# Cross-attention on one Trainium2 core: exponentials split in SBUF and turned by DMA transposes, weighted sum two units behind the scores

### What does this kernel compute?

```python
q = (x @ Wq).reshape(b, n, HEADS, DIM_HEAD)          # n = 64 latents, DIM_HEAD = 64
k = (context @ Wk).reshape(b, m, HEADS, DIM_HEAD)    # m = 1601
v = (context @ Wv).reshape(b, m, HEADS, DIM_HEAD)
sim = jnp.einsum('bihd,bjhd->bhij', q, k) * SCALE
attn = jax.nn.softmax(sim, axis=-1)
out = jnp.einsum('bhij,bjhd->bihd', attn, v).reshape(b, n, HEADS * DIM_HEAD)
return out @ Wout + bout
```

### What was edited?

The exponential of a unit is split into head and rest before it is turned, from one f32 buffer in SBUF: ScalarE copies the head in two halves, VectorE subtracts the rest in two halves. The SP queue turns the two f16 arrays with one DMA transpose each, from `hl` (double buffered, in the space of A) into one of two buffers `pts`. TensorE no longer transposes exponentials. The weighted sum of unit u-2 is issued behind the scores of unit u, and the turn of the result of unit u-3 behind that. Maximum, exponential and release of the scores' banks go by halves (columns 0 to 1023, and 1024 to 1600). ScalarE takes over one scaling and two small copies from VectorE. Context loads are issued from the same queue between the transposes, and a GpSimd memset clears the pad columns of `hl`. Most removed lines, which stand above, are left out of the diff.

```diff
@@ -73,11 +73,11 @@
         A = sb("A", 8 * T)
         CX = sb("CX", 2 * 3 * 1602, F16)
         CR = sb("CR", 2 * KT * 386, F16)
+        PT = sb("PT", 2 * KT * P, F16)
+        Pr = sb("Pr", KT * P + 1602)
         raw0 = sb("raw0", 1602)
         raw1 = sb("raw1", 1602)
         rawR = sb("rawR", KT * CD)
-        Pr = sb("Pr", 2 * 1602)
-        PT = sb("PT", 2 * KT * P, F16)
         On = sb("On", CD)
         WVO = sb("WVO", 4096)
         WQK = sb("WQK", 4096)
...
@@ -281,18 +282,29 @@
...
+        def load_columns(sp, L, b):
+
+            if isinstance(b, int) and b == 0 and L.g0:
+                sp.wait_ge(L0.prep, SPLITS * (B - 1) + 2)
+            elif not isinstance(b, int) or b > 0:
+                sp.wait_ge(L.prep, SPLITS * (b - 1) + 2)
+            bs = bass.ds(b, 1) if not isinstance(b, int) else slice(b, b + 1)
+            sp.dma_start(raw0[:, 0:NK], a["ctxT"][bs, 0:C0, :].rearrange("o c n -> (o c) n")).then_inc(L.raw, 16)
+            for lo in (0, C1):
+                sp.dma_start(raw1[lo:lo + C1, 0:NK], a["ctxT"][bs, C0:CD, :].rearrange("o c n -> (o c) n"))\
+                    .then_inc(L.raw, 16)
+
+        def load_rows(sp, L, b):
+
+            if isinstance(b, int) and b == 0 and L.g0:
+                sp.wait_ge(L0.prep, SPLITS * B)
+            elif not isinstance(b, int) or b > 0:
+                sp.wait_ge(L.prep, SPLITS * b)
+            bs = bass.ds(b, 1) if not isinstance(b, int) else slice(b, b + 1)
+            sp.dma_start(rawR[:, 0:(KT - 1) * CD].rearrange("p (t c) -> p t c", c=CD),
+                         a["ctx"][bs, 0:(KT - 1) * P, :].rearrange("o (t p) c -> p (o t) c", p=P)).then_inc(L.rows, 16)
+            sp.dma_start(rawR[0:KL, (KT - 1) * CD:], a["ctx"][bs, (KT - 1) * P:, :].rearrange("o n c -> (o n) c"))\
+                .then_inc(L.rows, 16)
 
...
@@ -305,6 +317,11 @@
             cx, cr = cx_of(par), cr_of(par)
             if n == 0:
                 v.wait_ge(L.raw, 48 * (b + 1))
+                if not isinstance(b, int) or b >= 2:
+                    v.wait_ge(L.scores, 2 * L.np * (b - 1))
+                elif L.g0:
+                    v.wait_ge(L0.scores, 2 * L0.np * (B - 1 + b))
...
-                        scores(pe, L, 0, 0, 0, True, p)
+                    scores(pe, L, 0, 0, 0, 0)
...
                            q_bank(h, c).rearrange("p (b q) -> p b q", b=B)).then_inc(L.wA, 1)
-                if h == L.heads - EARLY[L.g0]:
-                    unit_scalar_exp(s, L, 0, 0)
+            s.wait_ge(L.w, 2 * L.heads)
+            unit_scalar(s, L, 0, 0)
 
...
 
 
         CH = [(0, 512), (512, 512), (1024, 512), (1536, NK - 1536)]
+        HALVES = ((0, 1024), (1024, NK))
         PSf = PS[:, :, :].rearrange("p b n -> p (b n)")
-        scores_ps = PSf[:, 0:NK]
         pv_ps = PS[:, 7, 0:2 * CD + 1]
...
-        def scores(pe, L, b, u, par, first, n):
...
+        def scores(pe, L, b, u, par, s_):
+
 
             cx = cx_of(par)
...
+            if isinstance(u, int) and u < L.np:
+                pe.wait_ge(L.wA, 4 * (u + 1))
+                pe.wait_ge(L.wV, 4 * (u + 1))
+            if s_ % L.np == 0:
+                pe.wait_ge(L.prep, SPLITS * b + 2)
+            passes = [(L.qa, 0, 0), (L.qa, 0, 1), (L.qa, 1, 0), (L.qb, 0, 2), (L.qb, 1, 2)]
+            for half, group in enumerate(((0,), (1,), (2, 3))):
+                if not isinstance(u, int) or u > 0:
+                    if half == 0:
+                        pe.wait_ge(L.exp, 2 * u - 1)
+                    if half == 2:
+                        pe.wait_ge(L.exp, 2 * u)
+                for n, (q, hr, c) in enumerate(passes):
+                    for o, w in (CH[g] for g in group):
+                        i = pe.matmul(PSf[:, o:o + w], q[:, u, hr, :], cx[:, c, o:o + w],
+                                      start=(n == 0), stop=(n == 4))
+                if half:
+                    i.then_inc(L.scores, 1)
 
         def turn_result(pe, L, u):
 
-            pe.wait_ge(L.on, u + 1)
+            pe.wait_ge(L.on, 2 * u + 2)
+            if not isinstance(u, int) or u > 0:
+                pe.wait_ge(L.oT, u)
             pe.transpose(PS[:, 4, 0:P], On[:, 0:C0], ident[:, :])
             pe.transpose(PS[0:C1, 4, P:2 * P], On[:, C0:CD], ident[:, :]).then_inc(L.otr, 1)
 
...
+        def attend(pe, L, b, s_):
+
+            u = b * L.np + s_
+            n, cr = s_ // L.np, cr_of((s_ // L.np) % 2)
+            pt = pts[s_ % 2]
+            if s_ % L.np == 0:
+                pe.wait_ge(L.prep, SPLITS * (b + n + 1))
+            pe.wait_ge(L.turned[s_ % 2], 16 * L.np * b + 32 * (s_ // 2 + 1))
+            if not isinstance(u, int) or u > 0:
+                pe.wait_ge(L.on, 2 * u)
+            for t in range(KT):
                 w = min(P, NK - t * P)
                 pe.matmul(pv_ps, pt[0:w, 0, t, :], cr[0:w, t, 0:2 * CD + 1], start=(t == 0), stop=False)
                 i = pe.matmul(pv_ps[:, 0:CD + 1], pt[0:w, 1, t, :], cr[0:w, t, 0:CD + 1],
                               start=False, stop=(t == KT - 1))
-            if k == 3:
-                i.then_inc(L.pv, 1)
...
+
+        def unit_scalar(s, L, u, s_, free=None):
+
+
+            for half, (lo, hi) in enumerate(HALVES):
+                if half == 0:
+                    s.wait_ge(L.mx, 2 * u + 2)
+                if not isinstance(u, int) or u > 0:
+                    s.wait_ge(L.lo, 2 * u - 1 + half)
+                s.activation(Pe[:, lo:hi], PSf[:, lo:hi], ACT.Exp,
+                             bias=nmax[:, s_ % 2:s_ % 2 + 1]).then_inc(L.exp, 1)
+                if half == 0 and free is not None:
+                    s.wait_ge(L.turned[s_ % 2], free)
+                s.wait_ge(L.exp, 2 * u + half + 1)
+                s.copy(hl[:, s_ % 2, 0, lo:hi], Pe[:, lo:hi]).then_inc(L.hi, 1)
+
+        def unit_vector_max(v, L, u, s_, half):
+            lo, hi = HALVES[half]
+            v.wait_ge(L.scores, 2 * u + half + 1)
+            i = v.tensor_reduce(mx2[:, half:half + 1], PSf[:, lo:hi], AXX, ALU.max)
+            if half:
+                i.then_inc(L.mx, 1)
+                v.wait_ge(L.mx, 2 * u + 1)
+                v.tensor_reduce(nmax[:, s_ % 2:s_ % 2 + 1], mx2, AXX, ALU.max, negate=True).then_inc(L.mx, 1)
+
+        def unit_vector_rest(v, L, u, s_, free=None):
+
+            for half, (lo, hi) in enumerate(HALVES):
+                if half == 0 and free is not None:
+                    v.wait_ge(L.turned[s_ % 2], free)
+                v.wait_ge(L.hi, 2 * u + half + 1)
+                v.tensor_tensor(hl[:, s_ % 2, 1, lo:hi], Pe[:, lo:hi], hl[:, s_ % 2, 0, lo:hi], ALU.subtract)\
+                    .then_inc(L.lo, 1)
+
+        def turn_weights(sp, L, u, s_):
+
+            pt = pts[s_ % 2]
+            if not isinstance(u, int) or u >= 2:
+                sp.wait_ge(L.pv, u - 1)
+            sp.wait_ge(L.hi, 2 * u + 2)
+            sp.sem_inc(s_step)
+            if isinstance(u, int) and u == 0:
+                sp.wait_ge(L.wvs, 1)
+            sp.dma_start_transpose(pt[:, 0, :, :], hl[:, s_ % 2, 0, :]).then_inc(L.turned[s_ % 2], 16)
+            sp.wait_ge(L.lo, 2 * u + 2)
+            sp.sem_inc(s_step)
+            sp.dma_start_transpose(pt[:, 1, :, :], hl[:, s_ % 2, 1, :]).then_inc(L.turned[s_ % 2], 16)
+
+        def store_head(s, L, u):
+
+
+            s.wait_ge(L.otr, u + 1)
+            s.copy(L.qa[:, u, 0, :], PS[:, 4, 0:P])
+            s.copy(L.qb[0:C1, u, 0, :], PS[0:C1, 4, P:2 * P]).then_inc(L.oh, 1)
 
         def store_rest(v, L, u):
             v.wait_ge(L.oh, u + 1)
@@ -512,100 +529,154 @@
             v.tensor_tensor(L.qb[C1:P, u, 0, :], PS[0:C1, 4, P:2 * P], L.qb[0:C1, u, 0, :], ALU.subtract)\
                 .then_inc(L.oT, 1)
 
-        def normalise(v, L, u):
+        def weigh(v, L, u):
             v.wait_ge(L.pv, u + 1)
-            v.reciprocal(rden, pv_ps[:, CD:CD + 1]).then_inc(L.yx, 1)
+            v.reciprocal(rden, pv_ps[:, CD:CD + 1]).then_inc(L.on, 1)
+
+        def scale_rest(s, L, u):
+
+            s.wait_ge(L.on, 2 * u + 1)
             if not isinstance(u, int) or u > 0:
...
+                s.wait_ge(L.otr, u)
+            s.activation(On[:, :], pv_ps[:, CD + 1:], ACT.Copy, scale=rden).then_inc(L.osc, 1)
+
+        def add_head(v, L, u):
+            v.wait_ge(L.osc, u + 1)
             v.scalar_tensor_tensor(out=On[:, :], in0=pv_ps[:, 0:CD], scalar=rden, in1=On[:, :],
                                    op0=ALU.mult, op1=ALU.add).then_inc(L.on, 1)
 
         PAIRS = B // 2
+        LAG = 2
 
         def over_batch_pairs(eng, first, body):
 
             with eng.Fori(first, PAIRS - 1) as i:
-                body(i * 2, False)
-            body(B - 2, True)
+                body(i * 2)
+            body(B - 2)
 
         def units_tensor(pe, L):
...
+            def pair(b):
...
+                    u = b * n + s_
+                    if not start or s_ > 0:
+                        scores(pe, L, b + s_ // n, u, (s_ // n) % 2, s_)
+                    if start and s_ == LAG:
```

(204 more changed lines are left out.)

61 lines of the change are left out of this document (11 added, 50 removed).

### What does the profiler show before the change?

One profiled execution on the slowest core, in us unless ns is written; L12 is line 12 of the kernel. 1 busy time (PEld: TensorE's weight loads), 2 busy tenths in 40 slices (PEclk: granted clock), 3 DMA queues, 4 the chain that ended last, 5 costly groups with the idle time before them and its releaser, 6 DMA issues.

```text
span 1397.9 us, 27737 instructions
## 1 busy us (share of the span) xinstructions
PE 1309.1 (94%) x10156; PEld 889.5 (64%) x10156; DVE 1015.0 (73%) x2256; ACT 603.3 (43%) x1071; POOL 349.1 (25%) x197
## 2 busy tenths in 40 slices
PE   6999999999975999999999999999998888999997
PEld 2566666665633446666666666666665657888886
DVE  4688888884677357777777677777774547999887
ACT  3444444442543444444444344444442334555554
POOL 3233333332242002021111111122000204444443
PEclk8899999999977779999999999999999889999999
DMA  6833333335000001121203030400003003333330
GB/s 167 254 83 83 83 83 82 83 83 141 3 0 0 0 1 39 45 52 33 75 10 84 2 84 1 134 2 24 1 1 98 1 0 92 115 112 102 112 101 16
DMA packets 71026, 86.88 MB, mean 62 GB/s; under 512 B 6784, under 2 KB 65040, under 8 KB 70928
## 3 DMA queue, kind: packets, MB, share of 16 engines
q1 hardware_dynamic: 70928, 85.55, 21.6%
HBM read 85.01 MB, written 0.52 MB: 61 GB/s over the span
## 4 chain that ended last, share of the span: by engine, by line
PE 81%; DVE 11%; issue 3%; ACT 2%; DMA 1%; POOL 0%; SPq 0%; DVEq 0%; ACTq 0%
PE PS L417 24%; PE PS L447 14%; PE PS L428 10%; PE PS L448 7%; DVE raw L1357 3%; PE PS L367 3%; PE PS L1237 2%; PE PS L1267 2%; PE PS L1248 2%; PE PS L753 2%; PE PS L627 2%; PE PS L1227 1%; PE PS L779 1%; PE PS L621 1%; PE PS L354 1%
## 5 line engine op out<-in xcount | busy, mean ns | idle before, releaser
L479 ACT ACTIVATE Pr<-PS,small 128x1024 f32<-128x1024 f32 x192 | 167.7, 925 | 343.2 <-DVE small L493 343.2
L447 PE MATMUL PS<-CR,PT 128*128 128x385 f16 (+1 forms) x1248 | 315.7, 326 | 0.0
L448 PE MATMUL PS<-CR,PT 128*128 128x193 f16 (+1 forms) x1248 | 306.4, 245 | 0.0
L499 DVE TENSOR_TENSOR PT<-PS,PT 128x512 f16<-128x512 f32 (+1 forms) x384 | 208.3, 584 | 48.0 <-ACT PT L488 38.8
L417 PE MATMUL PS<-CX,QA 128*128 128x512 f16 (+1 forms) x1152 | 233.2, 339 | 4.0 <-issue 2.8
L488 ACT CAST PT<-PS 128x512 f16<-128x512 f32 (+1 forms) x384 | 175.6, 511 | 121.9 <-PE PS L428 116.5
L493 DVE TENSOR_REDUCE small<-PS 128x1 f32<-128x1601 f32 x96 | 175.1, 1824 | 63.5 <-PE PS L417 63.3
L447 PEld LDWEIGHTS PS<-CR,PT 128*128 128x128 f16 (+1 forms) x1248 | 120.8, 97 | 88.4
L428 PE MATMUL PS<-ident,Pr 128*128 128x128 f32 (+1 forms) x1248 | 174.5, 279 | 0.6 <-issue 0.6
L417 PEld LDWEIGHTS PS<-CX,QA 128*128 (+1 forms) x1152 | 107.1, 99 | 95.2 <-issue 14.9
L428 PEld LDWEIGHTS PS<-ident,Pr 128*128 128x128 f32 (+1 forms) x1248 | 139.8, 143 | 21.8 <-issue 10.2
(11 more groups left out here) (194 smaller groups left out, 1766.4 us busy)
## 6 DMA issues: line engine op xcount, KB each, us to landing
rawR<-ctx_dram SPq DMA_DIRECT2D x16, 1152.0 KB
QA<-fn_expert_gate_up_w_dram SPq DMA_DIRECT2D x64, 256.0 KB, 2.7
raw<-ctxT_dram SPq DMA_DIRECT2D x16, 800.5 KB, 5.3
raw<-ctxT_dram SPq DMA_DIRECT2D x32, 400.2 KB, 7.7
QA<-L_ffn_expert_down_w_dram SPq DMA_DIRECT2D x64, 128.0 KB, 2.5
QB<-L_ffn_w_dram SPq DMA_DIRECT2D x2, 1024.0 KB, 9.9
WQK<-L_xattn_Wq_dram SPq DMA_DIRECT2D x1, 1024.0 KB, 8.9
WVO<-L_xattn_Wo_dram SPq DMA_DIRECT2D x1, 1024.0 KB, 9.0
```

The costliest lines, as they stand in the source:

```text
L447: pe.matmul(pv_ps, pt[0:w, 0, t, :], cr[0:w, t, 0:2 * CD + 1], start=(t == 0), stop=False)
L448: i = pe.matmul(pv_ps[:, 0:CD + 1], pt[0:w, 1, t, :], cr[0:w, t, 0:CD + 1], start=False, stop=(t == KT - 1))
L479: s.activation(Pr[:, parity * 1602 + lo:parity * 1602 + hi], PSf[:, lo:hi], ACT.Exp, bias=nmax[:, parity:parity + 1]).then_inc(L.exp, 1)
L499: v.tensor_tensor(pt[0:w, 1, lo:hi, :], PS[0:w, bank, col:col + (hi - lo) * P].rearrange("p (t q) -> p t q", q=P), pt[0:w, 0, lo:hi, :], A ...
```

### What were the times without the change?

| | |
|---|---|
| time of the kernel, median of 3 | 1399.31 us (1398.26 to 1401.73) |
| span of the profiled execution | 1397.9 us |
| TensorE matmul busy | 1309.1 us (94%) |
| VectorE busy | 1015.0 us (73%) |
| ScalarE busy | 603.3 us (43%) |
| GpSimd busy | 349.1 us (25%) |
| DMA traffic | 86.88 MB, mean 62 GB/s |
| chain of waits, share of the span | TensorE 81%, VectorE 11%, issue 3%, ScalarE 2%, DMA 1% |

### What was predicted before the run?

The prediction took TensorE to bound both cross-attentions. With 96 units at 7.3 us instead of 8.37 (103 us less) and about 20 us given back, 1399 - 103 + 20 = 1316 us, range 1275 to 1400.

### What happened to the run time?

Slower: a run takes 2.3% more time than it did.

The changed kernel takes 1432.82 us (median of 4, 1424.95 to 1436.91) against 1399.96 us: 32.9 us more, ratio 1.0227 with a 95% interval of 1.0192 to 1.0261. It is slower, by 2.3%.

A forecast was written before the change was run, and what follows sets the result against it.

The forecast's parts named there:

- TensorE loses the transposes: Both cross-attentions: 13 transposes leave TensorE, about 1.45 us a unit, so it alone needs 6.9 us; 139 us less.
- every unit was priced at 7.3 us: Both cross-attentions, 96 units: each falls from 8.37 to 7.3 us, 103 us less in all.
- chain through VectorE and ScalarE: Each unit, scores in one set of banks: maximum, exponentials, copies, last subtraction, small steps sum to 7.0 us, level with TensorE.
- the last subtraction: VectorE's subtraction of the rest at the chain's end: estimated at 0.65 us a unit, from 0.58 us for 512 columns.
- the two copies: The f16 copies of the exponentials in the chain: estimated at 1.5 us a unit, from 511 ns for 512 columns.
- small steps and hand-overs: Remaining small work and hand-overs in each unit's chain: estimated at 1.2 us.
- Filling, draining and loads: Filling and draining two units twice, and transposes held up behind context loads: give back about 20 us.
- The strongest way to the other side: DMA queue: a unit's two transposes plus loads need 9.2 us, kernel about 1496 us; chance of slower overall 0.17.

### Why was the prediction wrong?

The prediction said 1316 us (1275 to 1400), the kernel took 1432.8.

- **What was right: TensorE loses the transposes.** The prediction took 1.45 us a unit off TensorE, from 8.37 to 6.9 us. An undisturbed unit now lasts 7.48 us, 0.49 of it TensorE's wait, and with that wait taken away (a second PSUM bank for the weighted sum) 6.81, so TensorE needs 6.8 us at most; its busy time fell by 113.5 us.

- **The step that failed: every unit was priced at 7.3 us, with VectorE's subtraction at the price that it had with a source in PSUM.** It now reads both sources from SBUF, and while a GpSimd subtraction of the context runs, it stands still: its first halves (1024 columns) took 2167 ns on average instead of 1230, and 104 us were lost over all halves. Most units with a collision last 8 to 11.5 us, so a unit of the first layer lasts 301.8 / 31 = 9.7 us on average, more than the 8.37 before, and one of the second 500.5 / 63 = 7.9. This is the main cause of the outcome. With most of GpSimd's subtractions left out and nothing else changed the kernel took 1367.5 us; with the first 1024 exponentials in PSUM and all of the work kept, 1378.6. Both are faster than before, beyond their intervals.

- **The trace of before had rows that warned of it.** Before the change VectorE's maximum, which reads PSUM, took 1.82 us in the 59 cases beside GpSimd's work as in the 37 without, and its subtraction of 512 columns, with one source in PSUM, 0.68 either way. But its cast of the context, SBUF to SBUF, took 1.48 to 1.82 us in the first layer, beside GpSimd's L330, and 0.98 us in the second, where GpSimd rested. One of them, in the kernel before:

```profile
53.71 3.02 POOL L330 TENSOR_TENSOR CX<-raw,CX 128x1601 f16<-128x1601 f32 x1 [23.86 <-DVE CX L313]
55.87 1.70 DVE L315 CAST CX<-raw 128x1601 f16<-128x1601 f32 x1
```

- **The rule behind the collision.** The Trainium skill, page "SBUF — State Buffer", section "SBUF: two separate sides", states that a VectorE instruction with two SBUF inputs and a GpSimd instruction that reads SBUF take a shared port pair in turn, whoever starts first holding it for the whole instruction. The traces agree: with the first 1024 exponentials in PSUM, a half with PSUM as one source took 1.22 us in the middle of a 3.22 us GpSimd subtraction, and the next half, with both in SBUF, 2.94 us instead of 0.75.

- **A loop was left out of the sum.** The prediction's chain through VectorE and ScalarE came to 7.0 us; it closes at 6.8, as the kernel with two banks for the weighted sum shows. Its terms were off both ways. The 0.58 and 0.51 us that it read for 512 columns are means over pieces of 512 and 65 columns, and 512 alone took 0.68 and 0.59. So the last subtraction took 0.75 us, not 0.65, and the two copies 1.7, not 1.5, while small steps and hand-overs took less than the 1.2 that it gave them. The undisturbed unit of 7.48 us is set by another loop: weighted sum, turned result, scores of the first half, their maximum, the read-out of the last weighted sum behind it, and the next weighted sum, which needs that bank. With a second bank alone the kernel took 1398.2 us, 34.6 less. Against the 7.3 us of the prediction the 7.48 are 0.18 us on each of 96 units, some 17 us.

- **Filling, draining and loads were put at 20 us; they cost more.** Start, middle and end of the two cross-attentions lost 27 us. One unit of the first layer took 28.9 us, 21.4 above an undisturbed one, because the context rows that VectorE needs stood in the queue behind a block of weights. With that block spread over four units these took 7.2 us less together, and the kernel 1421.4 us, 11.4 less, which is not clear of noise.

- **The sum put right, as an estimate.** Of the 117 us between 1316 and 1432.8, GpSimd's subtractions are 65 (what leaving most of them out gave back), the loop 17, and filling, draining and the block of weights 27 + 21 - 20 = 28, after the 20 that the prediction had allowed. These are 110, each measured by itself.

- **The strongest way to the other side named the wrong engine.** It had the two DMA transposes of a unit, with the loads in the same queue, setting the unit at 9.2 us, and the time at 1496. With two banks for the weighted sum, units of 6.81 us followed one another with both transposes in place, so the transposes alone do not need more. With most of the context loading left out, traffic fell by 37 MB and the time by 11.5 us, to 1421.3, again not clear of noise. The queue is not the main cause, though it is no longer free: it holds the block of weights, and TensorE waited 14 us in all for transposes.

- **TensorE's clock took a small part.** In the first layer its granted clock fell from 0.99 to 0.89 of full speed: by the clock's record it stood at the lower of its two levels (1.2 GHz) for 65 of 302 us, before for 7 of 268. The falls lie in or right behind the stretched units, in which TensorE had waited for VectorE. What such a fall costs can be read from neighbouring units. In the view by stretch, two units of the first layer with the same collision, with a fall (0.81) and without, and two of the second layer, without a collision and right behind two with one, again with a fall and without (length, busy time of PE, PEld, DVE, ACT and POOL, granted clock, DMA share, GB/s):

```profile
174.60:183.76 9.16, 8.66 (x51) 5.02 (x49) 8.29 (x11) 4.32 (x7) 3.23 (x1) 0.81 0.51 101
183.76:192.89 9.13, 6.99 (x51) 4.16 (x49) 8.26 (x11) 4.22 (x7) 3.23 (x1) 1.00 0.50 94
645.30:654.46 9.16, 8.67 (x51) 5.01 (x49) 4.96 (x10) 4.22 (x7) 0.00 (x0) 0.81 1.04 242
906.01:913.50 7.49, 6.99 (x51) 4.16 (x49) 5.01 (x9) 4.22 (x7) 0.00 (x0) 1.00 1.07 252
```

Beside this collision the fall cost nothing, as TensorE had that time over (9.16 against 9.13 us), and in three more units of the first layer, with a longer fall, 0.5 to 0.9 us; without a collision it cost 1.7 us. The second layer has four such units, some 7 us. With most of GpSimd's subtractions left out, or with the first 1024 exponentials in PSUM, they are gone, so these 7 us are part of what the two gave back.

- **What stays open.** What the clock cost in the first units and in the one of 28.9 us, in which it was low for 21 us, was not measured apart. Nor was it tried to put the pieces that helped together.

### What carries over to other kernels?

When an operand moves from PSUM to SBUF, look up what else runs at that time: a VectorE subtraction whose sources both lie in SBUF waited out a GpSimd one here, a cast from SBUF took longer beside one too, and a long GpSimd instruction that cost nothing beside PSUM reads then lies on the path. Price a software pipeline by every loop that closes over a single buffer, the small read-outs included, and not by busy times. Before a latency-bound transfer joins a queue, list the blocks that already use it.

### What did the runs show of the hardware?

- An f16 array of 128 x 1664 in SBUF turned by a DMA transpose lands 4.0 us after its issue (median), and the issue itself holds the SP queue for 1.5 to 1.9 us in half of the cases, up to 6.25 us behind the block of weights. The 192 transposes raised the packets from 71,026 to 396,637 and the DMA share of the second layer from 0.14 to 0.73.
- VectorE's subtraction f16 <- f32, f16 took the same alone with its f32 source in PSUM (1.22 us for 1024 columns) as with both in SBUF (1.23), but beside GpSimd's subtractions 1.22 us again in the first case and up to 3.67 in the second.
- VectorE's maximum over PSUM took 1.22 us for 1024 columns and 0.75 us for 577, in two pieces 0.15 us more than in one (1.82 us), and with the small one that joins them 0.3 us more.
- GpSimd is held up too: its subtraction of rows, 768 columns, took 1.60 us alone, and in the first layer after the change, beside VectorE's casts and subtractions, 1.90 to 2.58.
